# The turned maxima go ahead of projection and normalisation in an attention step

### Which function is being tuned?

```python
# per attention, 16 heads of 8 features, 16 sequences
att = jax.nn.softmax(energy / scale, axis=-1)       # energy = q k^T, plus bias or mask
out = jnp.einsum('bhqk,bhkd->bhqd', att, v)
out = out.transpose(0, 2, 1, 3).reshape(B, N, C) @ Wp   # plus bp or bo in two of the three
x = _layernorm(x + out)
```

### What does the change do?

In each step, TensorE's turn of the maxima moves from behind the output turns (and the builds) to a place ahead of the projection. It now waits until ScalarE has copied the turned output of sequence t - 4 out of pb(7), and the projection waits until VectorE has copied the turned maxima out. On VectorE, that copy and the spread move from behind the normalisation to a place ahead of the residual. No instruction of computation is added or removed.

```diff
@@ TensorE, step t
                 if g0 <= t - 1 < g1:
                     scores_t(t - 1, 1)
+                if t < g1:
+                    pe.wait_ge(nm_ready, t + 1)
+                    if t >= g0 + 4:
+                        pe.wait_ge(oh_made, t - 3)
+                    elif t:
+                        pe.wait_ge(mt_free, t)
+                    pe.transpose(pb(7).bitcast(BF16)[:, 0:P], nparts[:, :], ident_b[:, :]).then_inc(mt_ready, 1)
                 if g0 <= t - 4 < g1:
 
                     g = t - 4
                     pe.wait_ge(oh_made, g + 1)
+                    pe.wait_ge(mt_free, min(t + 1, g1))
                     pe.matmul(pb(7)[:, 0:D], oh[:, :], weights_of(g // NSEQ)[3], start=True, stop=True).then_inc(
                         proj_ready, 1)
...
                 build_at(last, t, 1, lambda *b: build_pe(pe, *b))
-                if t < g1:
-                    pe.wait_ge(nm_ready, t + 1)
-                    if t >= g0 + 4:
-                        pe.wait_ge(z_made, t - 3)
-                    elif t:
-                        pe.wait_ge(mt_free, t)
-                    pe.transpose(pb(7).bitcast(BF16)[:, 0:P], nparts[:, :], ident_b[:, :]).then_inc(mt_ready, 1)
@@ VectorE, step t
                     dve.tensor_tensor(nparts[:, H:2 * H], nmax[:, :], nparts[:, 0:H], ALU.subtract).then_inc(
                         nm_ready, 1)
+                if t < g1:
+
+                    dve.wait_ge(mt_ready, t + 1)
+                    dve.tensor_copy(mt_sb[:, :], pb(7).bitcast(BF16)[:, 0:P]).then_inc(mt_free, 1)
+                    dve.wait_ge(mt_free, t + 1)
+                    if t:
+                        dve.wait_ge(st_ready, 2 * t)
+                    dve.tensor_tensor(mexp, over(mt_sb[:, :], H), m_rows[:, :, :], ALU.mult).then_inc(mexp_ready, 1)
                 if g0 <= t - 4 < g1:
...
                     dve.tensor_tensor(onorm[:, :].rearrange("p (h d) -> p h d", h=H), ot[:, :, 0:HD],
                                       along(rden[:, :], HD), ALU.mult).then_inc(on_ready, 1)
-                if t < g1:
-
-                    dve.wait_ge(mt_ready, t + 1)
-                    dve.tensor_copy(mt_sb[:, :], pb(7).bitcast(BF16)[:, 0:P]).then_inc(mt_free, 1)
-                    dve.wait_ge(mt_free, t + 1)
-                    if t:
-                        dve.wait_ge(st_ready, 2 * t)
-                    dve.tensor_tensor(mexp, over(mt_sb[:, :], H), m_rows[:, :, :], ALU.mult).then_inc(mexp_ready, 1)
                 build_at(last, t, 1, lambda *b: build_dve(dve, *b))
```

### What does the profiler show before the change?

The page is one execution under the profiler, slowest core; times in us unless marked ns, Lnnn a source line. Parts: engine busy times, 40 slices in busy tenths (PEclk is TensorE's granted clock), DMA queues, the critical chain, the costliest instruction groups (busy, mean ns, idle before and its releaser), DMA issues.

```text
span 1278.6 us, 23636 instructions
## 1 busy us (share of the span) xinstructions
PE 904.3 (71%) x8077; PEld 718.3 (56%) x8138; DVE 652.3 (51%) x1784; ACT 539.0 (42%) x967; POOL 203.2 (16%) x228
## 2 busy tenths in 40 slices
PE   3187898675299998999898991666776587673443
PEld 1045565433299988899898990444554464451222
DVE  5064576645532313323133251665865677676887
ACT  3122232231166766666576662222322233244642
POOL 8011010000204222242222403110110011000000
PEclk9998898987599999999999995878988998895555
DMA  4852350048113222232222316324423532300000
GB/s 132 125 81 49 48 79 14 1 129 262 42 58 90 72 83 73 75 95 66 81 75 74 102 57 119 53 39 63 70 53 45 82 59 61 41 2 1 0 17 17
DMA packets 106115, 85.71 MB, mean 67 GB/s; under 512 B 10512, under 2 KB 96272, under 8 KB 106000
## 3 DMA queue, kind: packets, MB, share of 16 engines
q1 hardware_dynamic: 101584, 74.71, 27.4%
q0 software_dynamic: 4416, 9.45, 2.6%
HBM read 53.28 MB, written 29.80 MB: 65 GB/s over the span
## 4 chain that ended last, share of the span: by engine, by line
PE 33%; DMA 26%; DVE 14%; POOL 10%; issue 7%; ACT 5%; SPq 5%; ACTq 0%; POOLq 0%; DVEq 0%
DMA big<-parts_k 18%; PE bank L1320 7%; PE bank L1330 7%; SPq L322 5%; POOL slots_x L1144 3%; POOL scratch_b L1152 3%; DMA parts_k<-qkp 3%; DVE x_all L597 2%; PE bank L463 2%; PE bank L458 2%; DMA rest<-slots_x 2%; PE bank L441 2%; PE bank L433 1%; DMA scratch_b<-slots_y,small 1%; PE bank L454 1%
## 5 line engine op out<-in xcount | busy, mean ns | idle before, releaser
L546 ACT ACTIVATE scratch_e<-bank,score_scale 128x1024 f32<-128x1024 f32 x96 | 106.9, 1113 | 318.7 <-PE bank L468 201.2
L615 DVE TENSOR_REDUCE nmax<-bank 128x8 f32<-128x1024 f32 x96 | 117.4, 1223 | 183.7 <-PE bank L441 182.9
L1330 PE MATMUL bank<-big,qkp 128*128 x1472 | 197.8, 278 | 6.7 <-ACT qkp L1352 5.9
L1320 PE MATMUL bank<-qkp 128*128 128x128 f32 x1472 | 198.6, 279 | 5.3 <-ACT qkp L1346 3.4
L1320 PEld LDWEIGHTS bank<-qkp 128*128 128x128 f32 x1472 | 181.7, 194 | 9.2 <-ACT qkp L1346 5.0
L1330 PEld LDWEIGHTS bank<-big,qkp 128*128 128x128 f32 x1472 | 179.8, 193 | 9.7 <-issue 9.5
L1369 DVE COPY qkp<-bank 128x128 f32<-128x128 f32 x184 | 53.4, 290 | 230.5 <-PE bank L1311 200.0
L1346 ACT COPY qkp<-big 128x512 f32 x184 | 113.7, 618 | 81.3 <-issue 63.7
L1352 ACT ACTIVATE qkp<-bank 128x512 f32<-128x512 f32 x184 | 109.0, 592 | 40.4 <-PE bank L1320 31.2
L1144 POOL DMA_INDIRECT slots_x<-scratch_b,small x64 | 62.1, 970 | 205.4 <-DVE small L1272 188.4
L458 PE MATMUL bank<-big 128*128 128x128 bf16 x768 | 79.1, 229 | 8.9 <-DVE mx L661 6.1
(11 more groups left out here) (254 smaller groups left out, 1473.9 us busy)
## 6 DMA issues: line engine op xcount, KB each, us to landing
rest<-slots_x SPq DMA_DIRECT2D x40, 256.0 KB
big<-parts_q SPq DMA_DIRECT2D x72, 128.0 KB
big<-parts_k SPq DMA_DIRECT2D x72, 128.0 KB
slots_y<-scratch_b SPq DMA_DIRECT2D x20, 256.0 KB
slots_y<-chunks SPq DMA_DIRECT2D x20, 256.0 KB
parts_q<-qkp SPq DMA_DIRECT2D x12, 384.0 KB, 2.5
parts_k<-qkp SPq DMA_DIRECT2D x12, 384.0 KB, 3.5
big<-in_L_ffn_W SPq DMA_DIRECT2D x1, 4096.0 KB, 20.7
```

Source lines behind the costliest of these rows:

```text
L546: act.activation(probs[g % 2][:, 1024 * half:1024 * half + 1024], bank[1][:, :], ACT.Exp, scale=score_scale[:, s:s + 1]).then_inc(exp_done, 1)
L615: dve.tensor_reduce(nmax[:, 8 * half:8 * half + 8], heads(bank[0][:, :]), AX.X, ALU.max, negate=True).then_inc(s_free, 1)
L1320: mm = pe.matmul(pb(2 + j % 2)[:, P * c:P * c + P], w1_block[j % 2][:, P * c:P * c + P], xsT_sb[j % 2], start=True, stop=True, skip_group_ ...
L1330: mm = pe.matmul(pb(6 + j % 2)[:, 0:D], hT_sb[j % 2][:, P * c:P * c + P], w2_sb[:, bass.ds(e + P * c, D)], start=(c == 0), stop=(c == FC - 1))
```

### How long did it take before?

| what | value |
|---|---|
| device time, median of 3 | 1279.18 us |
| time of the profiled execution | 1280.36 us |
| its span | 1278.6 us |
| PE busy (matmuls) | 904.3 us, 71% |
| DVE busy | 652.3 us, 51% |
| ACT busy | 539.0 us, 42% |
| 45 to 245 us: PE waits for the stacked load (L433) | 57.4 us, 4 times |
| 850 to 1150 us: PE waits for the stacked load (L437) | 54.4 us, 6 times |
| one restack on the chain of waits, last transfer | 18.96 to 20.12 us |
| DVE spread L661, 48 times | 1.224 us each |

### Did it help?

Run time went up by 0.78%.

The kernel after took 1289.94 us (median of 20 runs, 1282.0 to 1301.14), the kernel before, in 20 runs of the same comparison, 1283.33 us (1269.64 to 1289.29). The two medians lie 6.6 us apart. The ratio on record, taken over the fast runs, is 1.0078 with a 95% interval of 1.0055 to 1.01: about 10 us slower, and between 7 and 13.

A forecast was written before the change was run, and what follows sets the result against it. Bound: a chain per chunk of four sequences, from stack landing through the next q and k build to store and restack. Seven transitions 7.5, first attention 3.5, second call's last chunk 1: +12 us, 1291 us, range 1283 to 1299.

The forecast's parts named there:

- Only the stretch up to the store of k counts: Each chunk's first step and start of the second: delaying k's last copy delays everything; third and fourth steps are mostly absorbed.
- VectorE loses a round trip that other work had covered: VectorE, each step: four operations had covered the maxima's trip over TensorE; now it stands idle for 0.6 us.
- TensorE reaches the build of q late, so VectorE then waits for ScalarE: Later chunks' first step: projection, output turns and build follow the copy; rest of q 0.9 us late, five transitions.
- The first two chunks of the second call, 1.5 us each: Two transitions where no scaling of an old chunk follows on VectorE: TensorE's own delay of about 1.5 us counts.
- The first call, 0.5 us for each chunk and each last step: First attention: parts ready when TensorE comes, only the copy's wait lost, 0.5; three transitions and four last steps, 3.5 us.
- The last chunks, 3 us: Last chunks of both calls, not absorbed: 0.5 us in each of the first's four last steps, +1 in the second.
- The way to the other side: Spread ends 0.8 us earlier; if it held the scores' transposes in most chain steps, 1273 us; over 1% faster: chance 0.05.

The follow-up runs named there:

- the four other kernels: New order in first steps only (1.0088) or other steps only (1.0011), against before; q built ahead of the turn (1.0033) or turned maxima in another bank (1.0004), against after.

### Why was the prediction right?

The forecast was 12 us more, to 1291 us, with most of it in the first step of each chunk. The kernel after took 1289.94 us. The ratio makes that 10 us more (7 to 13), the two medians 6.6. That 1291 comes so near is in part luck: the forecast started from 1279.18 us, and the kernel before took 1283.33 in the comparison. The direction, the place and the mechanism were right; most terms were too large.

**The main cause.** The change made the kernel slower (1.0078, 1.0055 to 1.01) because TensorE's turn of the maxima, and the wait for VectorE to copy it out, now stand ahead of the projection, the output turns and the build of the next chunk's q, in the one step of four whose build the next chunk's transfers wait for. In a later chunk of the second call the rest of q starts 0.7 us later for it: 0.4 by the wait for the copy and 0.3 by VectorE's bare round trip. With the new order in that step alone the kernel took 1.0088 (1.0057 to 1.0119) of the time before, all of the loss; with it in the other three steps alone, 1.0011 (0.9981 to 1.0041). With the turned maxima in another bank, so that the projection need not wait for their copy, it took 1.0004 (0.9971 to 1.0038). The traces give that wait about 4 us in the ten stretches that count, less than the ratios do; the rest of the difference is not traced to a step.

**Only the stretch up to the store of k counts.** Right. Ten chunks have a next one in their call; from the landing of their stacks to the stores of the next k they took 173.4 us in sum before and 183.4 after. Later steps of a chunk got longer too, but TensorE idles before the next stack: six such waits were 54.4 us before and 42.5 with the new order in the later steps only, at an unchanged time.

**VectorE loses a round trip that other work had covered.** Right in kind, too large in size: 0.6 us was put in, and 0.32 was measured between the maxima's parts and the copy. The prediction took the longest of the three waits seen before; they were 0.33, 0.32 and 0.59 us, and in the longest TensorE still had a step's transposed scores in front of the turn.

**TensorE reaches the build of q late, so VectorE then waits for ScalarE.** Right: 0.3 us was forecast (0.9 less the 0.6 of the round trip) and 0.31 us measured. Together the rest of q starts 0.7 us later in four of the five chunks from the third of the second call on, and 1.0 in the fifth, whose second scores began at the low clock; 0.9 was forecast (its terms add up to 0.8). The run with the other bank divides it: 0.4 of the 0.7 go back to the wait for the copy.

**The first two chunks of the second call, 1.5 us each.** This term was wrong. It let TensorE's whole delay count where VectorE has no scaling of older rows to do. In the second chunk such scaling does follow, and it lost 0.7 us, like the later ones (counted from the scores of the second eight heads on, since TensorE's clock scatters ahead of them). In the first chunk there is no projection yet, and the later build only fills time in which TensorE had waited 0.93 us for the spread: from the second reduction of maxima to the store it was 9.44 us before and 9.49 with the new order and the turned maxima in another bank, both at the full clock. The 2.9 us that this chunk lost in the profile after are the low clock (granted 0.50, 1.2 GHz, for 13 us; the build of q took 1.81 us on the chain instead of 0.91). Of the three kernels in which TensorE idled 1.74 us ahead of the turn there, two built q at the low clock and one at the full; the three with less idle time, 0.5 to 0.8 us, came to the full clock no later than in the build and kept it. So the order may bring the low clock on; that is not shown.

**The first call, 0.5 us for each chunk and each last step.** Its second and third chunk lost 0.64 and 0.65 us; here the parts were ready when TensorE came, as forecast, and TensorE waited only for the copy. The chain of waits of the third chunk, before and then after:

```profile
157.94 0.22 PE bank L502 x2
158.16 0.44 PE bank L511 x4
158.60 0.86 PE bank L352 x2
159.46 0.06 PE bank L520
```

```profile
158.68 0.07 PE bank L504
158.75 0.02 issue
158.77 0.24 DVE mt_sb L639
159.01 0.14 issue
159.14 0.46 PE bank L510 x2
```

Turn and copy lie ahead of the projection (L510) now: 0.46 us from 158.68 to 159.14, where there was 0.06 for the turn behind the build. The projection itself, which starts behind that wait, takes 0.46 us on the chain instead of 0.22, and the two make the 0.64. The first chunk lost 1.8 us, but 1.3 of them in the scores of its second eight heads, which ran at half the pace; with the new order in the later steps only, so with the old order in this one, they were as slow and this part of the chunk was 1.25 us longer than before. The order itself cost it 0.5.

**The last chunks, 3 us.** Not settled by itself. From the landing of the last stack to the end it was 171.0 us before and 171.8 after; in the four other kernels 171.0 to 172.4. From the first to the last spread of the first call's last chunk it was 27.9 us before and 28.9 after.

**The sum.** At an equal clock the order costs the ten stretches about 6.2 us: 0.5, 0.64 and 0.65 in the first call, 0.05, 0.7 and five times 0.74 in the second. The forecast had 9 for them. The other 3.8 of the 10.0 us between landing and store are TensorE's pace in that one execution: 1.3 and 2.9 in the two first chunks and 0.3 in the last, less 0.8 by which the second scores began sooner. With about 1 us in the last chunk of the first call that comes to 7, at the lower end of the ratio's 7 to 13 and near the 6.6 between the medians; what more there is, if anything, the traces do not place. The transfers between store and landing summed to 269.5 us before and 273.4 after, and to 267.5 to 272.3 in the four other kernels: the longer span of the profile after (15.7 us over before) holds 4 us of that scatter.

**The way to the other side** was that the earlier spread would end waits of the transposed scores. It does end them: before, the matmuls behind the spread's (L458) waited for it 17 times in the second call, 6.1 us in all; after, one wait of 0.7 us is left (L454). But all of them except one lay behind the stores of q and k, where time gained only lengthens TensorE's wait for the next stack, or in the last chunk. The one that counts is the 0.93 us in the call's first chunk, where the later build took its place.

### What carries over to other kernels?

A round trip to another engine cost nothing here where independent work stood behind its start, and its full length, 0.3 us, where its own consumer stood next; moving it ahead of that work moved the work behind two handovers. Before an order of operations is changed in every step, ask which step sets the next transfer, since the other steps' time here was free both to lose and to gain. Where two results share a half bank of PSUM, an earlier producer brings a wait for its reader as well, here 0.4 us a step. And a stretch of one profile is compared with another only at an equal granted clock: the largest single loss here, 2.9 us in one chunk, was the clock's.

### What did the runs show of the hardware?

In the profiles before and after, TensorE ran the first scores of every chunk but the first of the first call (below) at the low clock, after it had waited 3.1 to 29 us for the stack: four matmuls of the scores took 0.43 us on the chain, and 0.22 once the clock rose. The Trainium skill, "TensorE: Matmul & The Clock Gate", section "HAM oscillation — how this bites in real kernels", describes a loop whose pieces each start cold after a wait for a transfer; the traces here agree, with a granted clock of 0.50 in the window from 851.3 to 856 us of the profile after, behind a wait of 4.3 us. When it rose differed from chunk to chunk, which moved the start of the second scores by up to 1.1 us in the second call's later chunks (4.3 to 5.4 us after the landing, in one kernel). That is more than the 0.7 us that the change cost a chunk, so chunks were to be compared from the second scores on, and the first of the second call only from the second reduction on.

The clock can also fall again soon after it rose. With the new order in first steps only, in that chunk, it was 1.00 from 805.7 to 808.7 us, while TensorE was busy for 1.05 of the 3.00 us and then idle for 1.74, and 0.50 from 809.2 to 812.2, while it was busy throughout. With the turned maxima in another bank TensorE idled for the same 1.74 us and the clock stayed at 1.00. What decides between the two no run here shows.

In the first chunk of the first call the matmuls of the second scores took 1.04, 0.43, 0.85 and 0.44 us on the chain after, and within 0.01 us of that in the four other kernels, but 0.61, 0.22, 0.43 and 0.24 before, though the records grant the full clock there in all (1.00). What made them slow stays open.
